# Matrix product by two levels of seven products: sums gathered along a chain, bank-to-bank copies on ScalarE, no step work on GpSimd

### What is the reference?

```python
xn = _layernorm(x)
# recurrence branch
xB = einsum('bsd,nd->bsn', xn, B)
state = tanh(state @ A.T + xB_t)           # scan over the sequence, 128 states
y = states @ C.T + D * xn + xn
r = _layernorm(y) * gamma + beta
# feed-forward branch
h = silu(_tlin(xn, w1_w, w1_s)) * _tlin(xn, w2_w, w2_s)
h = gelu(_tlin(h, h1_w, h1_s))             # 4096 -> 4096
h = gelu(_tlin(h, h2_w, h2_s))             # 4096 -> 4096
return x + r + _tlin(h, w3_w, w3_s)
```

### What does the change do?

It concerns tiles 2 and 3 alone. The order of the inner products, their banks and their gathering change: ScalarE copies the bank of the first product (and later the sum of products 1, 3 and 5) into a second bank, and later products accumulate on top in the banks. Each output quarter of a step is then one bank plus at most one other operand. The step work of GpSimd (sum s1, subtractions, outer sums) goes: outer sums are made on VectorE, from the banks where possible. In tile 2 VectorE makes s1 and it is stored to memory; tile 3 loads it in place of the block a21. Weight sums and differences get other places in VectorE's list. The work of the recurrence branch is moved from one chunk in eight inner products to one in nine.

Core of the diff (removed blocks that stand in the code above are left out; the removed functions usum1 and merge of GpSimd too):

```diff
-INNER = (("a11", "b11", 0), ("s1", "t1", 1), ("s3", "t3", 2), ("s2", "t2", 3), ("a12", "b21", 0), ("a22", "t4", 1),
-         ("s4", "b22", 2))
+INNER = (("a11", "b11", 0), ("s3", "t3", 1), ("s2", "t2", 0), ("a12", "b21", 2), ("s1", "t1", 0), ("a22", "t4", 1),
+         ("s4", "b22", 3))
 BANKS = (1, 4, 2, 5, 0, 3)
 LAST2 = {"B11": "N2", "B12": "O3", "B21": "O2", "B22": "O1", "T1": "U0", "T2": "U1", "T3": "O3", "T4": "U1"}
 
 
-V_NOW = {"I": {2: ("c",), 3: ("b",), 4: ("d",)},
-         "A": {1: ("a",), 2: ("c",), 3: ("b",), 4: ("d",)},
-         "B": {1: ("a",), 2: ("c",), 3: ("b",), 4: ("d",)},
-         "X": {2: ("c",), 3: ("b",), 4: ("d",), 6: ("o4",)},
-         "O": {1: ("a",), 2: ("c",), 3: ("b",), 4: ("d",), 5: ("f1",), 6: ("f3",)}}
-V_NEXT = {"X": {0: ("o1",), 1: ("o3",), 2: ("o2", "q3", "q2")}, "O": {0: ("f2",)}}
-A_NOW = {"I": {1: ("a",), 5: ("f1",), 6: ("f3",)}, "A": {5: ("f1",), 6: ("f3",)}, "B": {5: ("f1",), 6: ("f3",)},
-         "X": {1: ("a",), 5: ("f1",), 6: ("f3",)}, "O": {}}
-A_NEXT = {"I": {0: ("f2",)}, "A": {0: ("f2",)}, "B": {0: ("f2",)},
-          "X": {0: ("f2",), 4: ("e2", "e3"), 5: ("e0", "e1")}, "O": {2: ("e2", "e3"), 3: ("e0", "e1")}}
-G_NOW = {"I": {}, "A": {6: ("u1", "u3")}, "B": {6: ("u1", "u3")}, "X": {5: ("u4", "u1"), 6: ("u3",)}, "O": {}}
-G_NEXT = {"I": {}, "A": {0: ("u2",)}, "B": {0: ("u2",)}, "X": {0: ("u2",)}, "O": {0: ("q3", "q2")}}
+PIECE = {"zx": (3, 1, 1), "px": (2, 0, 2), "f11": (0, 2, 3), "f22": (3, 0, 4), "f21": (2, 1, 5), "f12": (1, 3, 6)}
+LATER = {2: ("zx",), 3: ("px",), 4: ("f11",), 5: ("f22",), 6: ("f21",)}
+V_NOW = {"I": {5: ("f22",), 6: ("f21",)}, "A": LATER, "B": LATER, "O": LATER,
+         "X": {4: ("f11", "w11"), 5: ("f22",), 6: ("f21", "w22", "o22")}}
+V_NEXT = {"I": {}, "A": {0: ("f12",)}, "B": {0: ("f12",)}, "O": {0: ("f12",)}, "X": {0: ("f12", "w12"), 1: ("w21", "o21")}}
+SEEDS = {1: ("cp1",), 5: ("cpq",)}
+A_NOW = {"I": {1: ("cp1",), 2: ("zx",), 3: ("px",), 4: ("f11",), 5: ("cpq",)}, "A": SEEDS, "B": SEEDS, "O": SEEDS,
+         "X": {1: ("cp1",), 2: ("zx",), 3: ("px",), 5: ("cpq",)}}
+A_NEXT = {"I": {0: ("f12",)}, "A": {}, "B": {}, "O": {0: ("e2",), 2: ("e3",), 3: ("e0",), 4: ("e1",)},
+          "X": {2: ("e2",), 3: ("e3",), 4: ("e0", "e1")}}
...
+    def bank_free(t, n):
+
+        if n < 6:
+            return ((v_w, n_vw(t, 15, "add11a")), (v_w, n_vw(t, 15, "add11b")), (v_w, n_vw(t, 15, "add21a")),
+                    (v_w, n_vw(t, 15, "add21b")), (a_w, n_aw(t, 15, "sil12")), (v_w, n_vw(t, 15, "gate12")))[n]
+        h, i = divmod(n - 6, 4)
+        if i >= 2 and kind(t, h) == "I":
+            return k_a, KA[(t, h, ("f11", "f12")[i - 2])]
+        if i >= 2 and kind(t, h) == "X":
+            return k_v, KV[(t, h, ("w11", "w12")[i - 2])]
+        return k_v, KV[(t, h, ("f22", "f21", "f11", "f12")[i])]
...
+            if name == "a21" and t > TB:
+                src = hid_1[g].rearrange("p (h n) -> p h n", h=2)
+            else:
+                src = wsource(g // 28, g // 4 % 7, int(name[1]) - 1, int(name[2]) - 1, g % 4)
             e.dma_start(dst, src).then_inc(w_in[s], 16)
+
+        def keep_step(g):
+            s = RINGS[(TB, g)]["a21"]
+            e.wait_ge(k_s1, n_step(TB, g))
+            e.dma_start(hid_1[g], unit(TB, s)[:]).then_inc(w_out[s], 16)
...
+            if pos < 2:
+                e.wait_ge(*bank_free(t, 4 * g + i))
+            elif pos < 4:
+                e.wait_ge(k_a, KA[(t, g, "cp1")])
+            elif pos < 6:
+                name = ("px", "zx")[pos - 4]
+                if kind(t, g) in "IX":
+                    e.wait_ge(k_a, KA[(t, g, name)])
                 else:
...
+                    e.wait_ge(k_v, KV[(t, g, name)])
             else:
-                e.wait_ge(k_v, KV[(t, g, "b")])
+                e.wait_ge(k_a, KA[(t, g, "cpq")])
             if w in ("a11", "a12", "a22"):
                 u = RINGS[(t, g)][w]
                 e.wait_ge(w_in[u], LOADED[("u", t, g, w)])
+            elif w == "s1" and t == TB:
+                e.wait_ge(k_s1, n_step(t, g))
             elif w == "s1":
-                e.wait_ge(k_s1, n_step(t, g))
+                u = RINGS[(t, g)]["a21"]
+                e.wait_ge(w_in[u], LOADED[("u", t, g, "a21")])
             elif w == "s2":
                 e.wait_ge(k_s2, n_step(t, g))
             elif w == "s3":
...
                 for c in range(8):
                     o = h * 1024 + c * 128
                     q = e.matmul(out[:, h * 256:(h + 1) * 256], src[:, o:o + 128], rhs[:, c * 256:(c + 1) * 256],
-                                 start=(pos < 4 and h == 0 and c == 0), stop=(c == 7), skip_group_check=True)
...
+            q = [pq(g, i + 1) for i in range(4)]
+            dst = {"I": u, "A": u, "B": v, "X": q, "O": q}[kd]
+            if name[0] == "w":
+                i = {"w11": 0, "w12": 1, "w21": 2, "w22": 3}[name]
+                e.wait_ge(*made(t, g, "U", i))
+                if i < 2:
+                    e.tensor_tensor(u[i], kbank(t, g, 2 + i)[:], u[i], op=OP.add).then_inc(k_v, 1)
                 else:
...
+                    e.wait_ge(k_v, KV[(t, g, "f" + name[1:])])
+                    e.tensor_tensor(u[i], u[i], q[i], op=OP.add).then_inc(k_v, 1)
+                return
+            if name[0] == "o":
+                i = {"o21": 2, "o22": 3}[name]
+                e.wait_ge(*made(t, g, "V", i))
+                e.wait_ge(k_v, KV[(t, g, "w" + name[1:])])
+                e.tensor_tensor(q[i], q[i], v[i], op=OP.add).then_inc(k_v, 1)
+                return
+            i, b, pos = PIECE[name]
+            e.wait_ge(k_p, n_k(t, g, pos))
+            if name in ("f21", "f22"):
+                if name == "f22":
+                    e.wait_ge(k_a, KA[(t, g, "cpq")])
+                if kd in "IX":
+                    e.wait_ge(k_a, KA[(t, g, "px" if name == "f21" else "zx")])
+                else:
+                    e.wait_ge(k_v, KV[(t, g, "px" if name == "f21" else "zx")])
+                other = dst[i]
+            else:
+                home = "V" if kd == "X" or f == 6 else "U"
                 e.wait_ge(*made(t, g, home, i))
...
+                if kd in "XO" and quad_free(t, g):
+                    e.wait_ge(*quad_free(t, g))
+                other = (v if home == "V" else u)[i]
...
         def usum(t, g, name):
 
-            if name == "s2":
-                e.wait_ge(k_s1, n_step(t, g))
+            if name == "s1":
+                for n in ("a21", "a22"):
+                    u = RINGS[(t, g)][n]
+                    e.wait_ge(w_in[u], LOADED[("u", t, g, n)])
+                x = ubuf(t, g, "s1")
+                e.tensor_tensor(x[:], x[:], ubuf(t, g, "a22")[:], op=OP.add).then_inc(k_s1, 1)
+            elif name == "s2":
+                if t == TB:
+                    e.wait_ge(k_s1, n_step(t, g))
+                else:
+                    u = RINGS[(t, g)]["a21"]
+                    e.wait_ge(w_in[u], LOADED[("u", t, g, "a21")])
                 u = RINGS[(t, g)]["a11"]
                 e.wait_ge(w_in[u], LOADED[("u", t, g, "a11")])
                 if g:
...
                 e.wait_ge(w_in[u], LOADED[("u", t, g, "a22")])
                 e.wait_ge(k_s2, n_step(t, g))
                 if g:
-                    e.wait_ge(k_p, n_k(t, g - 1, 2))
+                    e.wait_ge(k_p, n_k(t, g - 1, 4))
+                    if t == TB:
+                        h, n = stored(("s1", g - 1))
+                        e.wait_ge(h, n)
                 else:
                     e.wait_ge(p_w, n_w(t, 14, 6, 1))
                 e.tensor_tensor(ubuf(t, g, "s3")[:], ubuf(t, g, "a22")[:], ubuf(t, g, "s2")[:],
...
             else:
                 u = RINGS[(t, g)]["a12"]
                 e.wait_ge(w_in[u], LOADED[("u", t, g, "a12")])
-                e.wait_ge(k_p, n_k(t, g, 3))
+                e.wait_ge(k_p, n_k(t, g, 2))
                 e.wait_ge(k_s3, n_step(t, g))
-                e.tensor_tensor(ubuf(t, g, "s4")[:], ubuf(t, g, "s2")[:], ubuf(t, g, "a12")[:],
+                e.tensor_tensor(ubuf(t, g, "s4")[:], ubuf(t, g, "a12")[:], ubuf(t, g, "s2")[:],
                                 op=OP.subtract).then_inc(k_s4, 1)
...
+            if pos == 5 and g + 1 < STEPS:
+                usum(t, g + 1, "s3")
             for name in V_NOW[kind(t, g)].get(pos, ()):
                 collect(t, g, name)
-            if pos == 4:
+            if pos == 2 and g + 1 < STEPS and t == TB:
+                usum(t, g + 1, "s1")
+            if pos == 3:
                 usum(t, g, "s4")
-            if pos == 6 and g + 1 < STEPS:
+            if pos == 4 and g + 1 < STEPS:
                 usum(t, g + 1, "s2")
-            if pos == 0 and g:
-                usum(t, g, "s3")
             names = tasks(lay, f)[s]
-            j = {0: 0, 3: 1, 5: 2}.get(pos)
+            j = {0: 0, 1: 1, 2: 2}.get(pos)
...
         def finish_step(t, g, name):
 
             lay, f, s, kd = g // 28, g // 4 % 7, g % 4, kind(t, g)
-            if name == "a":
```

(149 more changed lines are left out.)

24 lines of the change are left out of this document (1 added, 23 removed).

### What does the profiler show before the change?

One profiled execution on the slowest core, in us unless ns is written; L12 is line 12 of the kernel. 1 busy time (PEld: TensorE's weight loads), 2 busy tenths in 40 slices (PEclk: granted clock), 3 DMA queues, 4 the chain that ended last, 5 costly groups with the idle time before them and its releaser, 6 DMA issues.

```text
span 4847.1 us, 75971 instructions; the slowest of 8 cores (4820.2 to 4847.1 us)
## 1 busy us (share of the span) xinstructions
PE 4310.2 (89%) x25513; PEld 2546.0 (53%) x25792; DVE 3071.6 (63%) x3455; ACT 1178.4 (24%) x1896; POOL 1563.3 (32%) x1003
## 2 busy tenths in 40 slices
PE   6988998998998999999899898967889988886789
PEld 3433443343443444444345777755744577775574
DVE  5832244421574324533477889889957789988984
ACT  4422211111242221111154212111115421211110
POOL 4500002100240000100043575466513347546660
PEclk9999999999999999999999999989999999999899
DMA  6666887885426745653632444454553244445455
GB/s 165 169 149 147 176 192 177 195 181 179 161 79 221 256 170 197 206 194 143 212 123 89 139 152 140 150 184 154 168 192 126 92 140 157 139 142 188 151 168 194
DMA packets 270200, 794.95 MB, mean 164 GB/s; under 512 B 24064, under 2 KB 24192, under 8 KB 268544
## 3 DMA queue, kind: packets, MB, share of 16 engines
q1 hardware_dynamic: 245264, 696.40, 42.0%
q0 software_dynamic: 24560, 93.66, 12.1%
HBM read 676.00 MB, written 216.01 MB: 184 GB/s over the span
## 4 chain that ended last, share of the span: by engine, by line
PE 65%; DVE 15%; DMA 8%; issue 8%; POOL 2%; ACT 1%; SPq 1%; DVEq 1%; POOLq 0%; ACTq 0%
PE bank L1108 26%; PE bank L1162 17%; PE bank L1054 14%; PE bank L1216 7%; DVE ring L1548 2%; DMA ring<-h2t 2%; DVE slot L1562 2%; DMA ring<-h1t 2%; DVE tail L1548 2%; POOL u L2032 1%; DMA xin<-x 1%; DVE ring L1541 1%; DVE quad L1515 1%; DVE tb L1363 1%; DVE quad L1505 1%
## 5 line engine op out<-in xcount | busy, mean ns | idle before, releaser
L1108 PE MATMUL bank<-slot,ring 128*128 128x512 bf16 x7022 | 1589.1, 385 | 50.3 <-DVE part L1471 40.6
L1162 PE MATMUL bank<-slot,ring 128*128 128x256 bf16 x9664 | 1135.7, 278 | 194.0 <-DVE ring L1548 85.3
L1108 PEld LDWEIGHTS bank<-slot,ring 128*128 128x128 bf16 x7168 | 708.3, 99 | 900.9 <-issue 93.8
L1162 PEld LDWEIGHTS bank<-slot,ring 128*128 128x128 bf16 x9664 | 956.7, 100 | 355.1 <-issue 227.0
L1216 PE MATMUL bank<-ring,slot 128*128 128x512 bf16 x1813 | 423.4, 391 | 25.5 <-DMA ring<-w3s 9.3
L1162 PE MATMUL bank<-slot,tail 128*128 128x256 bf16 x2880 | 363.5, 282 | 76.9 <-DVE tail L1548 54.8
L1471 DVE TENSOR_TENSOR part<-bank,part 128x512 f32<-128x512 f32 x192 | 132.2, 688 | 465.4 <-PE bank L1108 464.9
L1445 DVE TENSOR_TENSOR part<-bank,part 128x512 f32<-128x512 f32 x384 | 262.2, 689 | 151.7 <-PE bank L1054 131.3
L1162 PEld LDWEIGHTS bank<-slot,tail 128*128 128x128 bf16 x2880 | 287.8, 101 | 131.0 <-issue 89.1
L1409 DVE TENSOR_TENSOR ring<-ring,ring 128x2048 bf16<-128x2048 bf16 x64 | 78.4, 1225 | 418.1 <-DMA ring<-h1t 121.6
L1216 PEld LDWEIGHTS bank<-ring,slot 128*128 128x128 bf16 x1856 | 184.2, 100 | 252.9 <-issue 52.5
(11 more groups left out here) (116 smaller groups left out, 4820.2 us busy)
## 6 DMA issues: line engine op xcount, KB each, us to landing
ring<-h2b SPq DMA_DIRECT2D x140, 512.0 KB, 4.9
ring<-h1b SPq DMA_DIRECT2D x138, 512.0 KB, 4.8
ring<-h1s SPq DMA_DIRECT2D x104, 512.0 KB, 5.0
ring<-h2s SPq DMA_DIRECT2D x102, 512.0 KB, 5.4
ring<-w12b SPq DMA_DIRECT2D x96, 512.0 KB, 4.4
ring<-w3s SPq DMA_DIRECT2D x84, 512.0 KB, 4.5
ring<-h1t POOLq DMA_DIRECT2D x64, 512.0 KB, 7.4
h1b<-ring SPq DMA_DIRECT2D x64, 512.0 KB, 4.8
```

What stands on the lines that cost most here:

```text
L1108: i = e.matmul(out[:], src[:, c * 128:(c + 1) * 128], chunks(rhs, c, c + 1), start=(c == 0 and pos in (0, 1, 3)), stop=(c == 15), skip_gro ...
L1162: q = e.matmul(out[:, h * 256:(h + 1) * 256], src[:, o:o + 128], rhs[:, c * 256:(c + 1) * 256], start=(pos < 4 and h == 0 and c == 0), sto ...
```

### How fast was the old version?

| what | us or share |
|---|---|
| median of 3 runs (range) | 4853.11 us (4837.84 to 4855.65) |
| profiled execution | 4848.68 us |
| its span, slowest core (range of cores) | 4847.1 us (4820.2 to 4847.1) |
| TensorE matmuls busy | 4310.2 us, 89% |
| VectorE busy | 3071.6 us, 63% |
| ScalarE busy | 1178.4 us, 24% |
| GpSimd busy | 1563.3 us, 32% |
| granted TensorE clock, mean of the slowest core | 0.963 |

### Faster or slower?

New time over old: 0.9611, so faster.

The kernel became faster: the ratio to the kernel before is 0.9611, 95% interval 0.9575 to 0.9648, over runs of 4649.4, 4659.0 and 4670.2 us. The profiled execution took 4649.4 us, its slowest core spanned 4647.9 us.

What follows compares the result with a forecast made beforehand. In tiles 2 and 3 TensorE was taken to wait mainly for VectorE, stretched by GpSimd. Idle falls from 334 to about 110 us, removing 224 us: 4853 - 224 = 4629 us, 8 times in 10 between 4575 and 4695.

Steps and rivals of the forecast that it cites:

- TensorE waits for VectorE and VectorE for GpSimd's contention: Two-level steps of tiles 2 and 3: TensorE idles mainly for VectorE, whose instructions are stretched by GpSimd's step work; 334 us idle.
- three stretched groups of instructions: VectorE's bf16 128x2048 rows at 2229 and 2690 ns and SBUF adds at 1536 ns: about 29 + 35 + 27 = 91 us.
- The idle time removed: TensorE idle in tiles 2 and 3 falls from 334 us to about 110 us, removing 224 us.
- The start: TensorE idle before the change: 144.5 us during 5,424 matmuls, scaled to 167 us a tile, 334 us for both.
- the rest: TensorE idle left in both tiles: about 110 us, from the untouched load, the layernorm stretch and a few us elsewhere.
- 69 us of s1 sums: Tile 2: VectorE gains one s1 sum a step, 56 x 1.23 = 69 us at unstretched speed.
- The stretch in which the layernorm of the recurrence shares VectorE: Per tile, 25 to 40 us of TensorE idle remains there; one-shot work of about 7 us every nine positions.
- the load that nothing changed: Wait before the L1000 matmuls for a load the diff leaves alone: 16 us per tile, about 32 us in two.
- The feared stall of 3.3 us a step: Copies between products 1 and 3, 5 and 7, behind in-order VectorE: 370 us over 112 steps, time about 4890 us; slower 0.04.

### Why the prediction came out right, and where its terms were off

What made the kernel faster is that GpSimd no longer keeps VectorE waiting. Before, GpSimd was busy 519 us in each 888 us stage of two-level steps, and a 128x2048 bf16 sum of VectorE took 2229 ns on average in it (1226 ns in the one-level tiles); after, 1216 ns. VectorE's busy time in tile 3's stage fell from 781 to 574 us and the stage from 887 to 759 us. With the old order kept and only GpSimd's sums and subtractions narrowed to 16 columns, the stages were 755 and 752 us and the kernel took 0.9414 of the time before (0.9386 to 0.9441); the outer sums of one kind of phase kept their width there. With GpSimd making just one 128x2048 sum (s1) a step again in tile 3, that stage went from 759 to 871 us and TensorE's idle time in it from 53 back to 137 us, of 149 before. The timeline of that run shows whole turns: a VectorE sum that began 0.40 us after a 4.06 us GpSimd sum took 4.73 us and ended 1.07 us behind it, and all 43 of VectorE's 128x2048 instructions that began while a long GpSimd instruction ran (over 1.5 us) ended 0.99 to 1.10 us behind it.

The Trainium skill, "SBUF — State Buffer", section "SBUF: two separate sides", puts it as a lock: VectorE's instructions with two SBUF inputs and GpSimd's that read SBUF take one port pair for a whole instruction, and "the other fully blocks". The trace agrees, with the 4.73 us above. Its section "Who interferes with whom" says that the order of issue decides who blocks; here too the trace agrees, since the VectorE sum that began first took 1.23 us, and GpSimd's behind it 4.64 us, against 4.06 us where GpSimd's began first.

Point by point:

- The prediction held that TensorE waits for VectorE and VectorE for GpSimd's contention. Both are shown by the two runs just told. It named three stretched groups of instructions, 91 us of stretching in 780 us; the whole is larger, since VectorE's 668 instructions of a stage took 588 us in place of 788 us with GpSimd's work narrowed.
- The idle time removed, forecast as 334 - 110 = 224 us, was mis-sized at both ends. Over the two stages TensorE idled 156 + 149 = 305 us before and 102 + 53 = 155 us after: 150 us went, 74 us less than forecast. The start was scaled up from one window of tile 2; the rest was set too low.
- The rest set too low lies in tile 2: 102 us where 55 us were forecast, against 53 us in tile 3. The prediction counted 69 us of s1 sums as work for VectorE but gave TensorE only a few us for them. With VectorE making s1 in tile 3 too, that stage rose from 759 to 825 us (medians 761 and 820). Nor did it see that VectorE would stand at that sum for loads: 77 us in tile 2. With the sum placed one product later those waits were 16 us and the stage took 794 instead of 828 us (medians of the eight cores).
- Not counted at all: TensorE's own busy time fell by 37 us in the two stages (1470 to 1433 us) at the same matmuls, and 12 us went outside the stages. Of the 37 us, 32 are in tile 3's stage, whose granted clock rose from 0.95 to 0.97; tile 2's fell from 0.96 to 0.95, so the clock alone doesn't explain them all. That gave 49 of the missing 74 us back. It is by this luck that 4629 us came as near as it did to the measured 4660 us.
- The stretch in which the layernorm of the recurrence shares VectorE was sized rightly. In tile 3 its two windows idle 26 + 19 = 44 us, of which 17 us is the load that nothing changed; 28 us remain, forecast 25 to 40. Of these TensorE's wait ended with VectorE for 13.5 us and with ScalarE for 11.6 us; the longest of the latter, 7.24 us, leads back to VectorE all the same, as the next point tells. Ahead of them 435 us of that stage idle 6 us, the first 389 us of tile 2's stage 33 us. The windows of the kernel after, the first figures being the stretch, its length and TensorE's busy time (the last row is tile 2's):

```profile
3785.00:4220.00 435.00, 428.98 (x3909) 381.39 (x3908) 318.36 (x374) 120.59 (x211) 0.00 (x0) 1.00 0.55 169
4220.00:4350.00 130.00, 104.09 (x896) 89.22 (x898) 104.37 (x120) 14.28 (x24) 18.29 (x14) 0.91 0.66 213
4350.00:4480.00 130.00, 111.43 (x949) 95.32 (x953) 107.49 (x132) 29.65 (x50) 12.89 (x11) 0.93 0.60 195
...
2631.00:3020.00 389.00, 356.00 (x3202) 311.63 (x3201) 295.95 (x353) 98.73 (x175) 0.00 (x0) 1.00 0.63 194
```

- The feared stall of 3.3 us a step behind the bank-to-bank copies did not come: TensorE waited 7.0 us for them in all of tile 2's stage and 5.5 us in tile 3's. It waited longer for ScalarE's copies from a bank to SBUF (L1900), which the prediction didn't name; that ScalarE was busy only 24% of the time did not prevent it. TensorE's waits for ScalarE in tile 2's stage and tile 3's (us, times, longest; L1889 and L1893 are the copies between banks):

```profile
PE bank L1188 <- ACT quad L1900: 15.8, 4, 8.4
PE bank L1188 <- ACT bank L1889: 5.4, 4, 1.8
...
PE bank L1188 <- ACT u L1900: 2.1, 1, 2.1
PE bank L1188 <- ACT bank L1893: 1.6, 4, 0.6
```

```profile
PE bank L1188 <- ACT quad L1900: 13.2, 5, 7.2
...
PE bank L1188 <- ACT bank L1889: 4.8, 4, 1.4
```

  In the wait of 7.24 us the copy stood in ScalarE's list behind a gelu that had waited 9.91 us for a VectorE add, and that add stood behind the layernorm's instructions in VectorE's list.
- What the reordering gives on its own stays open. Tile 3, with GpSimd nearly silent and no s1 to make, takes 759 us in the new order and 752 us in the old order with narrow GpSimd work, but the latter leaves most outer sums out, which the former makes on VectorE. The old order with its outer sums moved whole to VectorE was not tried.

### What carries over to other kernels?

If VectorE is the engine that others wait for, look up the mean duration of one instruction shape in a stage with busy GpSimd and in one without: where 1226 ns becomes 2229 ns, work given to GpSimd is taken from VectorE. In these runs that held for VectorE's instructions with both operands in SBUF; adds that read a bank kept their 0.68 us. One 4.3 us GpSimd instruction in each step of 13.5 us cost 112 us of an 871 us stage, more than the same sum in VectorE's own list (59 to 66 us), and storing that sum in one tile for the next cost no more than about 9 us. A sum taken over by an in-order engine belongs behind the work that others wait for and late enough for its loads: one product later gave 34 us here.

### What did the runs show that I had not expected?

- One GpSimd instruction a step brings back most of the loss: 83 of the 96 us of TensorE idle time that tile 3 had saved. The other 29 us of the 112 are TensorE's own busy time, at a granted clock of 0.94 in place of 0.97. VectorE was busy 132 us longer with the same list, and stood another 34 us waiting for GpSimd's result.
- GpSimd's instructions of 16 columns are far from free: 1072, 579 and 281 ns each, by group, against 2176, 1879 and 4352 ns at full width. In the stage of the old order with GpSimd's work narrowed it was still busy 180 us, part of it with outer sums left whole, yet VectorE's 668 instructions took 588 us, 200 us less than before.
- A ScalarE copy of 128x512 f32 from bank to bank took 579 to 587 ns in tile 2's stage, about the same as one from a bank to SBUF (572 to 616 ns).
